# A three-layer interaction tower on one core: the loads and the factors at its head, rearranged

## The chip, the cores and the metric

The kernel runs on 1 core of one Trainium2 chip. The metric is the device time of one execution in microseconds (us), the median of 3 runs.

## The reference

For 512 rows, 40 embeddings of 16 numbers are gathered from 40 tables into `e` (512 x 40 x 16). Three layers follow, each of which multiplies its input with `e` and mixes the pairs with a kernel, and the sum of each layer's output over the 16 numbers goes on to a small network:

```
x = x0 = e
for k in (k0, k1, k2):                      # (128,40,40), (128,128,40), (128,128,40)
    x = einsum('bhd,bmd,ohm->bod', x, x0, k)
    outputs.append(sum(x, axis=-1))
z = concatenate(outputs, axis=1)            # 512 x 384
h = max([z, dense_ctx] @ W_top1 + b_top1, 0)
h = max(h @ W_top2 + b_top2, 0)
y = h @ W_top3
```

## The kernel before, in words

The engines' programs are written out by hand, each in its own order, and meet at semaphores. The 512 rows are 4 tiles of 128; a tile is 4 chunks of 512 columns (32 rows by 16 numbers each), 16 chunks in all. A chunk is worked through in 40 slots (`k` counts them in a tile, `s` in a chunk, `q` is the chunk in the tile, `t` the tile): 4 groups of 128 columns by 10 blocks of four fields.

- **Layer 2 fills the slots.** A slot on PE (L832) is three matmuls of 512 columns into one of four PSUM banks, 0 to 3: the rounded x1 by the rounded k1 (`x1h`, `k1h`), `x1h` by the rest of k1 (`k1l`), the rest of x1 (`x1l`) by `k1h`. The group of the slot picks its 128 columns of x1. Even slots are taken up by DVE (L702, L706, four fields each, into `acc`), odd slots by ACT (L530, into `acc` or into one of four buffers `tmp_z`, which POOL adds to `acc`, L412). A bank is written again four slots on, so a late taker holds PE. In slot 3 of each group DVE sums the last group's `acc` to `x2t` (L675), for which POOL's adds must be done.
- **Layer 3** is a contraction of `x2t` with `diag` after each group (L807), copied to `gsb` by ACT (L504), and once a tile, from slot 29 of its last chunk, 40 matmuls with `k2w` (L813). PE waits there (L844) for `s_tail`, which all eight late loads raise.
- **Layer 1 of the next chunk** lies between the slots at places from tables: the gathered embeddings are split into three bf16 parts (ACT L463 and L468, DVE L628 and L633), turned by 64 small transposes (PE L757, the item "T"), copied to `x0s` (ACT L471), spread to three copies (PE L774, the item "U1"), copied to `u1` (ACT L494); SP then makes shifted copies `v` by 21 DMAs (L330) and, after the item "PICK", the diagonal matrix `diag` by 8 (L337). DVE multiplies `u1` with seven of the `v` (L646) and PE sums the products with `k0w` in bank 4 (L798, two matmuls each). ACT rounds the result to `x1h` (L511) and DVE takes the rest (L661).
- **Layer 1 of the first chunk** has nothing to lie beside. Its seven factors are made by PE itself (`shifted`, L790), in turn in the two banks 5 and 6, so that factor i+2 waits for product i. Slot 0 waits for the whole of x1 (L823).
- **The head of the program.** SP loads the ids, `consts`, k0 and its turned copy, `mask`, and k1 in five parts of 512 KB (L318 to L320); then it waits for `x0t` and issues the 8 DMAs of `diag`, then k2 in one DMA of 2.5 MB (L355), the top network's weights in seven more (L356 to L363), and only then comes to the chunks. POOL issues one gather for each field (L377): 10 for chunk 0, 10 for chunk 1, `FIRST_AHEAD` = 6 more, and the rest between its adds at the slots of `EARLY_AT`. ACT rounds the parts of k1 (L452), four before chunk 0's embeddings and the fifth after `x0t`; DVE takes their rests (L618), the fourth before the seven products and the fifth behind them. PE runs 18 matmuls of no use (`warm`, L873) from the first part of k1 on, 3 more behind chunk 0's transposes and 4 more behind the first factor.
- **Chunk 1's embeddings.** ACT and DVE split them at once after x1 of chunk 0, ahead of slot 0 of their own programs (L573, L574, L737, L738). PE turns them behind slot 1 (`AT_TURN_1`), and makes the three copies behind slot 3 (`AT_U1_0`); the seven products follow at the slots of `AT_PAIRS_0`.

```
act.wait_ge(s_emb_first[c], QK * 16)             # L462, split0_first: all ten gathers of the chunk
if s == 0: pe.wait_ge(s_x1l, c + (BASE + 1))     # L822, L823
old = k - BLK_BANKS                              # L825: the slot four back must be taken
```

## Time and profile before

| | |
|---|---|
| median of 3 runs | 687.11 us (686.76 to 687.34) |
| the profiled execution, its own time | 686.99 us |
| its span | 684.9 us |
| PE busy, share of the span | 664.5 us, 97% |
| DVE, POOL, ACT busy | 548.8, 487.8, 455.7 us |
| bytes moved by DMA | 37.64 MB |

The profile is of one execution. Its span runs from the first to the last instruction; the profiled execution's own time is 2.1 us more. PE is busy nearly throughout, so an idle stretch of PE is what a change can take away; other engines' idle time costs nothing unless PE waits for it. The rows of the timeline give a start, a duration, the engine, the line and the operation, and in brackets the engine's idle time ahead of it with what ended it. Consecutive matmuls overlap in the rows: a slot's matmuls start 0.23 us apart at full clock, though each row has 0.39 us.

### The profile page before, as it was taken

What the parts mean: (1) busy time and instruction counts of PE and PEld (TensorE: products, weight loads), DVE (VectorE), ACT (ScalarE), POOL (GpSimd) and SP (SyncE); (2) the same over time, 40 slices, a digit from 0 to 9 for tenths busy, and PEclk for the clock granted to TensorE, in tenths of its full rate; (3) what the DMA queues carried; (4) which work ended last, traced back from release to release, by engine and by line L of the source; (5) the groups of instructions that cost most, each with busy time, mean ns of one, the idle gap of its engine ahead of it and who ended that gap; (6) DMA issues with size and microseconds to landing.
All of it is one profiled execution on the core that took longest, in us unless ns stands there. A gap on an engine that the chain in (4) does not pass through costs nothing.

```text
span 684.9 us, 11694 instructions
## 1 busy us (share of the span) xinstructions
PE 664.5 (97%) x3222; PEld 489.4 (71%) x3222; DVE 548.8 (80%) x1522; ACT 455.7 (67%) x1447; POOL 487.8 (71%) x427
## 2 busy tenths in 40 slices
PE   2889999999999999999999999999999999999998
PEld 1467777777887777777787777777787777777783
DVE  5578899989669898989669898989749898989910
ACT  3266867687466867777556876777557776768812
POOL 6779898878567788868657788878748564656710
PEclk9999999999999999999999999999999999999999
DMA  7362120203012030303103030302103020210000
GB/s 245 106 211 59 44 71 27 85 6 104 7 40 71 21 90 10 101 6 94 18 22 88 3 106 7 98 14 75 37 2 106 5 91 16 75 32 1 1 1 0
DMA packets 35399, 37.64 MB, mean 55 GB/s; under 512 B 17885, under 2 KB 21085, under 8 KB 35206
## 3 DMA queue, kind: packets, MB, share of 16 engines
q1 hardware_dynamic: 30214, 35.58, 16.3%
q0 software_dynamic: 5120, 1.32, 2.1%
q8 instruction: 25, 0.41, 0.2%
q14 instruction: 40, 0.33, 0.2%
HBM read 9.75 MB, written 0.00 MB: 14 GB/s over the span
## 4 chain that ended last, share of the span: by engine, by line
PE 94%; POOL 3%; DMA 1%; issue 1%; ACT 0%; DVE 0%; ACTq 0%; POOLq 0%
PE ps L832 66%; PE ps L798 13%; PE ps L813 5%; PE ps L807 5%; POOL emb_first L377 3%; PE ps L906 1%; DMA emb_first<-in_tables,rows_first 1%; PE ps L940 1%; PE ps L767 1%; PE ps L774 1%; PE ps L757 0%; PE ps L945 0%; DMA ids_first<-in_ids_first 0%; PE ps L782 0%; PE ps L911 0%
## 5 line engine op out<-in xcount | busy, mean ns | idle before, releaser
L412 POOL TENSOR_TENSOR acc<-acc,tmp_z 128x512 f32<-128x512 f32 x256 | 331.4, 1295 | 133.6 <-ACT tmp_z L530 124.1
L706 DVE SCALAR_TENSOR_TENSOR acc<-ps,x0t,acc 128x128 f32<-128x128 f32 x1152 | 322.8, 343 | 66.8 <-PE ps L832 64.7
L530 ACT ACTIVATE tmp_z<-ps,x0t 128x128 f32<-128x128 f32 x1024 | 293.5, 371 | 120.7 <-PE ps L832 119.6
L832 PE MATMUL ps<-k1h,x1h 128*128 128x512 f32 x640 | 306.4, 479 | 1.7 <-DVE x1l L661 1.7
L832 PE MATMUL ps<-k1l,x1h 128*128 128x512 f32 x640 | 253.6, 396 | 0.0
L832 PE MATMUL ps<-k1h,x1l 128*128 128x512 f32 x640 | 252.7, 395 | 0.0
L832 PEld LDWEIGHTS ps<-k1h,x1h 128*128 128x128 f32 x640 | 120.5, 188 | 54.5 <-DVE acc L706 22.4
L832 PEld LDWEIGHTS ps<-k1l,x1h 128*128 128x128 f32 x640 | 120.9, 189 | 40.9 <-issue 16.6
L832 PEld LDWEIGHTS ps<-k1h,x1l 128*128 128x128 f32 x640 | 120.7, 189 | 29.4
L383 POOL DMA_INDIRECT emb<-in_tables,rows_now x120 | 115.1, 959 | 20.1 <-POOL acc L412 8.3
L798 PE MATMUL ps<-p,k0w 120*128 120x512 f32 x224 | 114.5, 592 | 0.0
L530 ACT ACTIVATE acc<-ps,x0t 128x128 f32<-128x128 f32 x256 | 73.2, 370 | 42.9 <-PE ps L832 42.9
L675 DVE TENSOR_REDUCE x2t<-acc 128x128 f32<-128x768 f32 x65 | 98.7, 1519 | 2.8 <-issue 2.1
L646 DVE TENSOR_TENSOR p<-ps,v 120x512 f32<-120x512 f32 x105 | 71.5, 681 | 0.0
L504 ACT COPY gsb<-ps 128x328 f32<-128x328 f32 x65 | 49.7, 765 | 8.8 <-PE ps L807 8.7
L702 DVE TENSOR_SCALAR acc<-ps,x0t 128x128 f32<-128x128 f32 x128 | 38.9, 346 | 18.6 <-PE ps L832 18.6
L798 PEld LDWEIGHTS ps<-p,k0w 120*128 120x128 f32 x224 | 42.0, 189 | 11.8 <-DVE p L646 2.6
L377 POOL DMA_INDIRECT emb_first<-in_tables,rows_first x40 | 39.7, 993 | 10.3 <-issue 8.2
L807 PE MATMUL ps<-diag,x2t 128*128 128x328 f32 x130 | 46.4, 438 | 0.0
L813 PEld LDWEIGHTS ps<-gsb,k2w 128*128 128x128 f32 x320 | 40.4, 191 | 4.7 <-issue 2.9
L813 PE MATMUL ps<-gsb,k2w 128*128 128x128 f32 (+1 forms) x320 | 40.6, 277 | 0.0
L807 PEld LDWEIGHTS ps<-diag,x2t 128*128 128x128 f32 x130 | 24.4, 188 | 11.9 <-issue 7.2
(62 smaller groups left out, 189.1 us busy)
## 6 DMA issues: line engine op xcount, KB each, us to landing
v<-u SPq DMA_DIRECT2D x315, 80.0 KB
k1raw<-in_k SPq DMA_DIRECT2D x5, 512.0 KB, 9.4
k2w<-in_k SPq DMA_DIRECT2D x1, 2560.0 KB
diag<-x0t SPq DMA_DIRECT2D x128, 10.0 KB
emb<-in_tables,rows_now POOLq DMA_INDIRECT x120
w<-in_W_top SPq DMA_DIRECT2D x1, 768.0 KB
emb_first<-in_tables,rows_first POOLq DMA_INDIRECT x40, 2.5
consts<-in_consts SPq DMA_DIRECT2D x1, 564.0 KB, 4.1
```

What stands on the lines that cost most here:

```text
L377: nc.gpsimd.indirect_dma_start(emb_first[:, c % 2, k, :], None, t_["tables"], bass.IndirectOffsetOnAxis(ap=rows_first[:, c * QK + k:c * QK ...
L383: nc.gpsimd.indirect_dma_start(emb[:, k // QK, k % QK, :], None, t_["tables"], bass.IndirectOffsetOnAxis(ap=rows_now[:, k:k + 1], axis=0)) ...
L412: nc.gpsimd.tensor_tensor(acc[:, n % 2, ACC:, :], acc[:, n % 2, ACC:, :], tmp_z[:, (adds(k) - 1) % TMP_RING, :, :], ALU.add).then_inc(s_ad ...
L504: nc.scalar.copy(gsb[:, :, place * GB:(place + 1) * GB].rearrange("p m b -> p b m"), ps[:, MISC, 0:GB * (M + 1)].rearrange("p (b m) -> p b ...
L530: last_ = nc.scalar.activation(out[:, r, :], ps[:, k % BLK_BANKS, r * H:(r + 1) * H], ACT.Copy, scale=x0t[:, q % 2, n, m:m + 1])
L646: nc.vector.tensor_tensor(p1[:, at % P1_RING, :], straight, shifted, ALU.mult).then_inc(s_p1, 1)
L675: nc.vector.tensor_reduce(x2t[:, slot, :], acc[:, slot, :, :].rearrange("p r h -> p h r"), AX.X, ALU.add).then_inc(s_x2t, 1)
L706: nc.vector.scalar_tensor_tensor(out=out, in0=src, scalar=factor, in1=out, op0=ALU.mult, op1=ALU.add).then_inc(s_y4, 1)
L798: nc.tensor.matmul(ps[:, ACC1, :], k0w[:, i, :], p1[:, (K1B * q + i) % P1_RING, :], start=(i == 0), stop=(i == K1B - 1)).then_inc(s_mm1, 1)
L807: nc.tensor.matmul(ps[:, MISC, 0:GB * (M + 1)], x2t[:, (g - 1) % 2, :], diag[:, q % 2, n, :, :].rearrange("p b m -> p (b m)"), start=True, ...
L813: mm = nc.tensor.matmul(ps[:, bank, 0:n], k2w[:, m, :], gsb[:, m, 0:n], start=(m == 0), stop=(m == M - 1))
L832: mm = nc.tensor.matmul(ps[:, k % BLK_BANKS, :], x_[:, q % 2, cols], w_[:, R * b:R * (b + 1), :].rearrange("p m o -> p (m o)"), start=(i = ...
```

## The change

Six edits, all of which touch the first 40 slots or what comes ahead of them, but for where late loads are issued.

1. **k1's parts.** SP issues three parts of k1, waits until all ten gathers of chunk 0 have landed, and issues the last two. ACT rounds three parts ahead of chunk 0's embeddings and two after `x0t`; DVE takes the fourth rest after the third product and the fifth after the fifth.
2. **The late loads.** k2 comes in fifths on a semaphore of its own, two behind `diag` of chunks 1 and 2 and one behind that of chunk 3; the seven loads of the top network come behind the first chunk of tile 1. Layer 3 waits for k2 alone.
3. **Factors in five banks.** `V_BANKS` is (5, 6, 1, 2, 3): factors 1 to 4 are made in a row, factors 5 and 6 behind the first two pairs of layer 1. The 4 idle matmuls behind the first factor are gone.
4. **x1's first 128 columns lead.** ACT rounds them alone, DVE takes their rest alone, and slot 0 starts; ACT then rounds the other 384 columns, and DVE takes their rest in slot 2. Slot 10 waits for that.
5. **Chunk 1's turn.** Its split lies in slots 0 to 2 of ACT and DVE but for ACT's first piece, the transposes behind slot 4 (before: 1), the three copies behind slot 6 (before: 3), the seven products at 11 to 30 (before: 8 to 30).
6. **Gathers.** `FIRST_AHEAD` is 4, and two more gathers lie in the early slots.

```diff
--- before.py
+++ after.py
@@ -68,8 +68,8 @@
 AT_PAIRS = [5 + 4 * i for i in range(K1B)]
-AT_TURN_1, AT_U1_0 = 1, 3
-AT_PAIRS_0 = [8, 12, 15, 19, 23, 26, 30]
+AT_REST_1, AT_SPLIT_1, AT_SPLIT2_1, AT_TURN_1, AT_U1_0 = 0, 1, 2, 4, 6
+AT_PAIRS_0 = [11, 14, 17, 20, 23, 27, 30]
@@ -80,14 +80,14 @@
 GATHER_AT = [GATHER_FROM + j * 37 // 10 for j in range(HK)]
-FIRST_AHEAD = 6
-EARLY_AT = [1, 3, 5, 7] + [9 + j * 31 // 10 for j in range(QK + HK)]
+FIRST_AHEAD = 4
+EARLY_AT = [1, 3, 5, 7, 9, 11] + [13 + j * 29 // 10 for j in range(QK + HK)]
...
 WARM = 18
-KEEP_WARM = (3, 4)
+KEEP_WARM = 3
@@ -222,7 +222,7 @@
         ACC1, L3_BANK, U1_BANK, MISC = 4, 5, 6, 7
-        V_BANKS = (5, 6)
+        V_BANKS = (5, 6, 1, 2, 3)
@@ -315,9 +318,17 @@
             load(mask[:, :], "mask", s_mask)
-            for i in range(5):
+            def load_fifth(out, name, i, s):
                 m = slice(i * M // 5, (i + 1) * M // 5)
-                sp.dma_start(k1raw[:, m, :], t_["k1"][:, m, :]).then_inc(s_k1[i], 16)
+                sp.dma_start(out[:, m, :], t_[name][:, m, :]).then_inc(s, 16)
+            for i in range(3):
+                load_fifth(k1raw, "k1", i, s_k1[i])
+            sp.wait_ge(s_emb_first[0], QK * 16)
+            for i in range(3, 5):
+                load_fifth(k1raw, "k1", i, s_k1[i])
@@ -336,6 +347,17 @@
                     sp.dma_start(diag[rows, slot, :, b, 0:M], x0t[rows, slot, :, :]).then_inc(s_diag[slot], 16)
+            def load_top():
+                sp.dma_start(w1[:, :, :], t_["W_top1"][0:3 * P, :].rearrange("(k p) n -> p k n", p=P)
+                             ).then_inc(s_tail, 16)
+                load(w1d[:, :], "w1d", s_tail)
+                sp.dma_start(w2[:, :, :], t_["W_top2"].rearrange("(k p) n -> p k n", p=P)).then_inc(s_tail, 16)
+                load(w3[:, :], "w3", s_tail)
+                load(b1[:, :], "b1", s_tail)
+                load(b2[:, :], "b2", s_tail)
+                load(dense[:, :], "dense", s_tail)
@@ -346,21 +368,17 @@
                         spread((q + 1) % 2, misc_count(t, q, "PICK", 0))
+                    if t == 0 and q < 3:
+                        for i in range(2 * q, min(2 * q + 2, 5)):
+                            load_fifth(k2w, "k2", i, s_k2)
+                    if t == 1 and q == 0:
+                        load_top()
...
             spread(0, BASE + 2)
-            load(k2w[:, :, :], "k2", s_tail)
-            sp.dma_start(w1[:, :, :], t_["W_top1"][0:3 * P, :].rearrange("(k p) n -> p k n", p=P)
-                         ).then_inc(s_tail, 16)
-            load(w1d[:, :], "w1d", s_tail)
-            sp.dma_start(w2[:, :, :], t_["W_top2"].rearrange("(k p) n -> p k n", p=P)).then_inc(s_tail, 16)
-            load(w3[:, :], "w3", s_tail)
-            load(b1[:, :], "b1", s_tail)
-            load(b2[:, :], "b2", s_tail)
-            load(dense[:, :], "dense", s_tail)
@@ -451,7 +469,7 @@
                 nc.scalar.copy(k1h[:, m, :], k1raw[:, m, :]).then_inc(s_k1h, 1)
-            for i in range(4):
+            for i in range(3):
@@ -530,6 +548,8 @@
                         last_.then_inc(s_z4, 1)
+                    if t == 0 and k == AT_SPLIT_1:
+                        split1_first(1)
@@ -568,10 +588,13 @@
             took_pick(0, BASE, BASE + 2)
-            round_k1(4)
-            lead_x1(0, 0)
+            for i in range(3, 5):
+                round_k1(i)
+            act.wait_ge(s_mm1, K1B + BASE)
+            nc.scalar.copy(x1h[:, 0, 0:P], ps[:, ACC1, 0:P]).then_inc(s_x1h_first, 1)
+            act.wait_ge(s_x1l_first, 1)
+            nc.scalar.copy(x1h[:, 0, P:], ps[:, ACC1, P:]).then_inc(s_x1h, 1)
             split0_first(1)
-            split1_first(1)
@@ -582,7 +605,7 @@
             nc.scalar.copy(z3[:, (TILES - 1) * P:], ps[:, MISC, 0:P + LAG]).then_inc(s_z3, 1)
-            act.wait_ge(s_tail, 8 * 16)
+            act.wait_ge(s_tail, 7 * 16)
@@ -715,6 +738,13 @@
                             rest_x1(c + 1, (q + 1) % 2)
+                    if t == 0 and k == AT_REST_1:
+                        split_rest_first(1)
+                    if t == 0 and k == AT_SPLIT2_1:
+                        split2_first(1)
+                        dve.wait_ge(s_x1h, BASE + 1)
+                        nc.vector.tensor_tensor(x1l[:, 0, P:], ps[:, ACC1, P:], x1h[:, 0, P:].bitcast(F32),
+                                                ALU.subtract).then_inc(s_x1l, 1)
@@ -724,18 +754,18 @@
             split2_first(0)
-            rest_k1(3)
...
                     dve.wait_ge(s_took, BASE + 1)
-                multiply(i, u1[:, :], ps[0:KP, V_BANKS[i % 2], :])
-            rest_k1(4)
-            rest_x1(0, 0)
-            split_rest_first(1)
-            split2_first(1)
+                multiply(i, u1[:, :], ps[0:KP, V_BANKS[i % len(V_BANKS)], :])
+                if i in (2, 4):
+                    rest_k1(3 + i // 4)
+            dve.wait_ge(s_x1h_first, 1)
+            nc.vector.tensor_tensor(x1l[:, 0, 0:P], ps[:, ACC1, 0:P], x1h[:, 0, 0:P].bitcast(F32),
+                                    ALU.subtract).then_inc(s_x1l_first, 1)
@@ -785,9 +815,9 @@
             def shifted(i):
-                if i >= 2:
-                    pe.wait_ge(s_p1, BASE + i - 1)
-                nc.tensor.matmul(ps[0:KP, V_BANKS[i % 2], :], copies[:, (i + 1) * KP:(i + 2) * KP], x0s[:, 0:CH],
+                if i >= len(V_BANKS):
+                    pe.wait_ge(s_p1, BASE + i - len(V_BANKS) + 1)
+                nc.tensor.matmul(ps[0:KP, V_BANKS[i % len(V_BANKS)], :], copies[:, (i + 1) * KP:(i + 2) * KP], x0s[:, 0:CH],
@@ -819,7 +849,9 @@
                     g, n, b = k // BLOCKS, s // BLOCKS, k % BLOCKS
-                    if s == 0:
+                    if k == 0 and t == 0:
+                        pe.wait_ge(s_x1l_first, 1)
+                    elif s == 0 or (t == 0 and k == BLOCKS):
@@ -841,7 +873,7 @@
                         if s == AT_L3:
-                            pe.wait_ge(s_tail, 8 * 16)
+                            pe.wait_ge(s_k2, 5 * 16)
@@ -877,18 +909,18 @@
             turn_first(0, 0, s_turned)
-            warm(KEEP_WARM[0])
+            warm(KEEP_WARM)
...
             turn_back(0, BASE + 2)
-            warm(KEEP_WARM[1])
-            shifted(1)
+            for i in range(1, len(V_BANKS)):
+                shifted(i)
...
                 layer1(0, 0, i)
-                if i + 2 < K1B:
-                    shifted(i + 2)
+                if i + len(V_BANKS) < K1B:
+                    shifted(i + len(V_BANKS))```

In the order of the instructions, PE in layer 1 of chunk 0 stood so before (L782 is "PICK", L873 the idle matmuls, L790 a factor, L798 a pair of layer 1):

```order
L782 MATMUL ps<-pick,x0s 128x40 x4
L873 MATMUL ps<-k1h 128x512 x4
L790 MATMUL ps<-x0s,copies 120x512
L798 MATMUL ps<-p,k0w 128x512
L790 MATMUL ps<-x0s,copies 120x512
L798 MATMUL ps<-p,k0w 128x512
```

and stands so now (L812, L820 and L828 are the lines above):

```order
L812 MATMUL ps<-pick,x0s 128x40 x4
L820 MATMUL ps<-x0s,copies 120x512 x4
L828 MATMUL ps<-p,k0w 128x512
L820 MATMUL ps<-x0s,copies 120x512
L828 MATMUL ps<-p,k0w 128x512
L820 MATMUL ps<-x0s,copies 120x512
L828 MATMUL ps<-p,k0w 128x512 x5
```

Four factors stand ahead of the first pair, and the last five pairs have no factor between them.

DVE from chunk 0's products to slot 0 stood so before (L646 a product, L618 the rest of a part of k1, L661 the rest of x1, L628 and L633 chunk 1's split, L702 and L706 slot 0):

```order
L618 TENSOR_TENSOR k1l<-k1raw,k1h 128x1024
L646 TENSOR_TENSOR p<-u,ps 120x512 x7
L618 TENSOR_TENSOR k1l<-k1raw,k1h 128x1024
L661 TENSOR_TENSOR x1l<-ps,x1h 128x512
L628 TENSOR_TENSOR rest_first<-emb_first,parts_first 128x160
L633 TENSOR_TENSOR parts_first<-rest_first,parts_first 128x16x10
L702 TENSOR_SCALAR acc<-ps,x0t 128x128 x2
```

and stands so now, up to the end of slot 3:

```order
L669 TENSOR_TENSOR p<-u,ps 120x512 x3
L641 TENSOR_TENSOR k1l<-k1raw,k1h 128x1024
L669 TENSOR_TENSOR p<-u,ps 120x512 x2
L641 TENSOR_TENSOR k1l<-k1raw,k1h 128x1024
L669 TENSOR_TENSOR p<-u,ps 120x512 x2
L767 TENSOR_TENSOR x1l<-ps,x1h 128x128
L725 TENSOR_SCALAR acc<-ps,x0t 128x128 x2
L729 SCALAR_TENSOR_TENSOR acc<-ps,x0t,acc 128x128 x2
L651 TENSOR_TENSOR rest_first<-emb_first,parts_first 128x160
L729 SCALAR_TENSOR_TENSOR acc<-ps,x0t,acc 128x128 x4
L656 TENSOR_TENSOR parts_first<-rest_first,parts_first 128x16x10
L746 TENSOR_TENSOR x1l<-ps,x1h 128x384
```

Both rests of k1 moved in between the products, and chunk 1's split moved behind the products of slots 0 and 2.

## Rows read from the trace of the kernel before

**Rows 1.** The page: PE's busy time, share of the span and instructions.

```profile
PE 664.5 (97%) x3222; PEld 489.4 (71%) x3222; DVE 548.8 (80%) x1522; ACT 455.7 (67%) x1447; POOL 487.8 (71%) x427
```

**Rows 2.** The chain of waits, 12 to 48 us: start, duration, what.

```profile
28.36 7.14 DMA emb_first<-in_tables,rows_first
```

**Rows 3.** The timeline of PE: chunk 0's head, slots 0 to 10, and chunk 1.

```profile
13.05 6.95 PE L873 MATMUL ps<-k1h 128*128 128x512 f32 x18 [13.05 <-ACT k1h L452]
...
19.93 0.65 PE L757 MATMUL ps<-ident_b,parts_first 32*32 32x32 bf16 x64
...
22.59 1.17 PE L873 MATMUL ps<-k1h 128*128 128x512 f32 x4
...
29.21 2.07 PE L798 MATMUL ps<-p,k0w 120*128 120x512 f32 x4
32.93 0.48 PE L832 MATMUL ps<-k1h,x1h 128*128 128x512 f32 x1 [1.66 <-DVE x1l L661]
...
37.26 0.91 PE L757 MATMUL ps<-ident_b,parts_first 32*32 32x32 bf16 x64 [2.68 <-DVE parts_first L633]
38.10 0.50 PE L832 MATMUL ps<-k1h,x1h 128*128 128x512 f32 x1
...
46.13 0.39 PE L832 MATMUL ps<-k1h,x1h 128*128 128x512 f32 x1
...
48.42 1.02 PE L798 MATMUL ps<-p,k0w 120*128 120x512 f32 x2
...
49.51 0.40 PE L832 MATMUL ps<-k1l,x1h 128*128 128x512 f32 x1
...
75.75 0.39 PE L832 MATMUL ps<-k1h,x1h 128*128 128x512 f32 x1
...
84.14 0.62 PE L832 MATMUL ps<-k1h,x1h 128*128 128x512 f32 x1
```

**Rows 4.** The timeline of DVE: first and seventh product, what follows, slot 23's sum.

```profile
22.52 0.69 DVE L646 TENSOR_TENSOR p<-u,ps 120x512 f32<-120x512 f32 x1 [1.64 <-ACT u L494]
...
29.41 0.69 DVE L646 TENSOR_TENSOR p<-u,ps 120x512 f32<-120x512 f32 x1 [0.39 <-PE ps L790]
30.01 1.22 DVE L618 TENSOR_TENSOR k1l<-k1raw,k1h 128x1024 fp32r<-128x1024 f32 x1
...
36.06 0.42 DVE L628 TENSOR_TENSOR rest_first<-emb_first,parts_first 128x160 f32<-128x160 f32 x1 [3.39 <-ACT parts_first L463]
...
43.68 1.13 DVE L706 SCALAR_TENSOR_TENSOR acc<-ps,x0t,acc 128x128 f32<-128x128 f32 x4
...
60.40 1.55 DVE L675 TENSOR_REDUCE x2t<-acc 128x128 f32<-128x768 f32 x1 [0.55 <-DVE acc L706]
```

**Rows 5.** The timeline of ACT: chunk 0's split, `x0t`, k1's last part, x1.

```profile
18.10 0.47 ACT L463 CAST parts_first<-emb_first 128x160 bf16<-128x160 f32 x1 [0.75 <-DMA emb_first<-in_tables,rows_first]
...
22.84 0.29 ACT L500 COPY x0t<-ps 128x160 f32<-128x160 f32 x1 [0.41 <-PE ps L782]
23.02 1.05 ACT L452 CAST k1h<-k1raw 128x1024 fp32r<-128x1024 f32 x1
31.36 0.59 ACT L511 CAST x1h<-ps 128x512 fp32r<-128x512 f32 x1 [7.29 <-PE ps L798]
```

**Rows 6.** PE's windows: stretch, length, busy (matmuls), granted clock, DMA share, GB/s.

```profile
39.20:42.20 3.00, 3.00 (x9) 0.50 1.00 280
```

**Rows 7.** The timeline of SP: k2's load, and chunk 1's shifted copies.

```profile
28.48 0.58 SPq L304 DMA_DIRECT2D k2w<-in_k  x1
...
41.92 16.16 SPq L330 DMA_DIRECT2D v<-u  x21
```

**Rows 8.** The tile `emb_first`, 0 to 40 us: its gathers from issue to landing.

```profile
DMA to landing us min/median/max: 2.2/3.5/7.4
```

**Rows 9.** The timeline of POOL: chunk 0's tenth gather; slot 19's add.

```profile
15.37 1.12 POOL L377 DMA_INDIRECT emb_first<-in_tables,rows_first  x1 [0.30 <-issue]
...
59.04 1.28 POOL L412 TENSOR_TENSOR acc<-acc,tmp_z 128x512 f32<-128x512 f32 x1
```

4 lines of the change are left out of this document (added).

## The prediction, on record before the changed kernel was run

> **What bounds the kernel now.** I read the page first: PE is busy for 664.5 of 684.9 us [rows 1], so only idle or slow PE time can be won. Then I read PE's timeline against itself. A chunk whose slots run unhindered is the measure: chunk 1 starts at 75.75 and its slot 10 at 84.14, 8.39 us for ten slots with one layer 1 pair among them [rows 3]. In chunk 0 slot 0 starts at 32.93 and slot 10 at 46.13, 13.20 us [rows 3]. After slot 10 the chunk holds the same matmuls whether it is chunk 0 or 1, so whatever the change does must show in two numbers: when slot 0 starts, and how long slots 0 to 9 take.
>
> A layer 1 pair costs 0.86 us: the row before it starts at 48.42, the second matmul of the next slot at 49.51, and 0.23 of the 1.09 us is that slot's first matmul [rows 3]. Chunk 0 has no pair in its first ten slots, but one transpose item of 0.65 us [rows 3], so unhindered they would take 8.39 - 0.86 + 0.65 = 8.2 us. They take 5.0 us more. The timeline says where: PE sat idle for 2.68 us ahead of the transposes at 37.26, which waited for DVE's split of chunk 1 [rows 3]. That split waited in turn for the last gather of chunk 1, issued at 28.36 and landed 7.14 us later [rows 2], while gathers of that stretch landed in 2.2 us at best and 3.5 in the median [rows 8]. It was overtaken: k2's 2.5 MB were issued at 28.48 [rows 7]. And from 39.2 to 42.2 PE ran at half the clock (granted 0.50), nine matmuls in 3.0 us [rows 6], which costs 1.5 us. The rest, 0.8 us, is slow transposes and matmuls at the edges of it.
>
> **Part A: chunk 0's start.** The tenth gather of chunk 0 was issued at 15.37 [rows 9] and ACT could start at 18.10 [rows 5], 2.7 us later, with k1's parts in flight beside it. With two parts held back it may land in 2.2 us [rows 8], 0.5 earlier. But PE's 18 idle matmuls last until 20.00, and the transposes started at 19.93 [rows 3]; since matmuls overlap, the next one could start at 19.6 at the earliest. I take 0.3 (between 0 and 0.5). The first product moves from 22.52 [rows 4] to 22.2.
>
> **Part B: layer 1 of chunk 0.** Before, seven products ran from 22.52 to 30.10, 1.08 us apart once running: each product waited for a factor, each factor for a product [rows 4], and the second factor stood behind 1.17 us of idle matmuls [rows 3]. The last four matmuls ended at 31.28 [rows 3], 1.18 us after the last product. Now the factors are there, and DVE sets the pace. Its steps back to back are 0.60 for a product (29.41 to 30.01) and 1.2 for a rest of k1 [rows 4]: 3 products, a rest, 2, a rest, 2 are 7 x 0.60 + 2 x 1.2 = 6.6 us, so from 22.2 to 28.8, the last result at 28.9. PE has seven pairs of 0.86 and two factors of about 0.2, 6.4 us; pair 6 can start with its product at 28.3, pair 7 at 29.15, and with 1.18 behind that layer 1 ends at 30.3. ACT is ready for the two roundings of k1 at 22.8 and takes 1.05 each [rows 5], so the first is there when DVE comes to it at 24.0, if the data is. The two parts are issued at about 17.7, with little else in flight; by the gathers' median of 3.5 us [rows 8], and 1.5 more for the second, they land at 21 and 23, and the second is wanted only at 23.9. The slowest gather's 7.4 us would make the first 2 us late, which is the rare end. Gain by here 1.0 us, A included (bounds: 0.4 if PE's pairs and DVE's rests do not mesh, 1.3 if the pairs follow each other without a gap).
>
> **Part C: from layer 1 to slot 0.** Before: 31.28 to 32.93, 1.65 us, of which ACT's 0.59 and DVE's 0.69 (as a product) for 512 columns [rows 4, 5]. For 128 columns ACT's nearest row is 160 columns in 0.29 [rows 5]; for DVE I take 0.32, between a quarter and a half of 0.69. With the same 0.37 between them it is 0.98. Slot 0 starts at 31.3 instead of 32.93: **1.65 us** (bounds 1.0 and 2.1).
>
> **Part D: slots 0 to 9.** Chunk 1's last gather is issued at about 28.2 and lands by 31 (2.2 to 3.5 us), about when ACT asks for it: behind the 384 columns, at 31.5. Then slots and split share the engines. DVE gets slot 0 at 32.2 (a slot's result is there 0.9 us after its start, three matmuls 0.23 apart and the last 0.4 long), four steps in 1.1 us [rows 4]; the first rest of the split, 0.42 [rows 4]; slot 2, 1.0; the last piece, some 0.4. That makes 35.1. ACT's piece between them is done at 34.4, behind slot 1. PE ends slot 4 at 34.9 and turns chunk 1 at 35.2: a wait of 0.3 to 0.4 us instead of 2.68. Behind it DVE has the 384 columns (0.55) and the sum of slot 3 (1.5 [rows 4]) and takes slot 4 at 37.0 to 38.0, which slot 8 needs at 38.7; slot 6 is taken by 39.7, slot 10 needs it at 39.9. So slots 0 to 9 take 8.2 + 0.4 = 8.6 us instead of 13.2: **4.6 us** (bounds: 5.0 without any wait, 2.5 with a second late buffer and a half-clock stretch). This counts the clock as full: the idle time ahead of it shrinks from 1.66 and 2.68 us [rows 3] to about 1 and 0.4.
>
> **What costs nothing.** POOL issues two gathers more in the early slots, about 1.1 us; before, slot 19's add ended at 60.32 [rows 9] and DVE's sum waited for it until 60.40, having idled 0.55 us [rows 4], with no wait of PE behind. Now the same add ends some 2.5 us behind PE's slot 23 instead of 1.8; DVE idles 1.1 us there, and PE's four banks cover this just about. If not, it costs up to 0.7. Two fifths of k2 go out behind `diag`; 21 DMAs for the shifted copies take 16.16 us from 41.92 [rows 7], and 8 for `diag` at the same 0.77 make 22 us of a chunk of 37, so some 12 us are to spare for two fifths or the seven top loads. The first product of chunk 1 now comes 3.7 us behind `u1`; its three DMAs take 2.3 us to issue, so it may be late by some tenths on DVE, not on PE. Layer 3's wait for k2 comes over 130 us later.
>
> **The sum.** 1.65 + 4.6 = 6.2 us against the profiled execution's 686.99: **680.8 us**. The median of the runs, 687.11, is 0.1 above that execution, which I leave out.
>
> **The rivals.**
> - *The clock falls once more* (0.13). The 4 idle matmuls are gone, and PE still waits before slot 0 and behind slot 4. A stretch like the one of 39.2 to 42.2 costs 1.5 us [rows 6]: 682.3. Against it: the idle time ahead of that one was over four times as long.
> - *POOL or a bank holds PE* (0.12). The densest stretch of DVE is slots 2 to 8; each late bank moves all that follows. With 0.7 for the add above and as much for slots 8 and 10: 682.2.
> - *The gather is late anyway* (0.05): if k2 was not what delayed it, the transposes wait as before for a landing at 28.2 + 7.1 = 35.3, the split ends near 37, and of D only 2.6 us are left: 682.8.
> - *Slower* (0.03). The clock falls already around 22 and does not rise until PE works without gaps. At half clock the 6.4 us of layer 1 and 8.2 us of slots 0 to 9 take up to 14.6 us more, of which the loop's old waits no longer hide any: 687.0 - 6.2 + 14.6 = 695.4. It decides from 12.4 us at half clock on, since half of it is loss. Against it: the one fall behind the warm-up came after waits of 1.66 and 2.68 us within 6 us [rows 3, 6], and nothing like them stands in layer 1 now. *TensorE: Matmul & The Clock Gate* of the Trainium skill (section "Loop structure matters more than you think") holds that the loop nest decides the clock, and that matmuls which wait between bursts run cold; by that rule taking idle matmuls out of a stretch with waits speaks against this change, and the time would be this rival's. The trace agrees that a fall came behind a long wait [rows 3, 6]; the waits left are shorter.
>
> **How the numbers follow.** The forecast has 0.67: A to D within their bounds, 680.0 to 681.8. The next three, 0.30 together, lie at 682.2 to 682.8 and less if they come in part, more if two meet. The range 679.8 to 683.2 leaves out the slower rival and the doubled cases. About 0.2%, 1.4 us, is what a measurement of this kernel can tell from no change; every case but the slower one gains over 3 us. Faster 0.96, within 0.2% 0.01, slower 0.03.
>
> **What would show it.** In the new profile: slot 0 near 31.3; slot 10 near 39.9; the last gather of chunk 1 lands within 3.5 us; ahead of the transposes PE idles under 0.5 us; granted clock 1.00 from 31 to 45; chunk 1 starts near 69.6, 6.2 us earlier, and this lead is the same at the end. A lead that shrinks between chunk 1 and the end would mean that a load issued later holds somebody. The forecast is wrong if slot 0 starts after 32 (k1's parts or DVE's order), or if slots 0 to 9 take over 9.5 us.

## The result and the profile after

The changed kernel takes **683.46 us** (median of 4 runs, 683.43 to 684.07), the kernel before beside it 687.23 (4 runs, 686.76 to 687.89): ratio 0.9947, 95% interval 0.9929 to 0.9964. The medians are 3.77 us apart. The profiled execution took 684.07 us (span 681.9), 2.92 us less than that of before (686.99), which is less than half of the 6.2 us that the prediction worked out from that execution. The gain is real, and both 680.8 and the whole range up to 683.2 lie below the result.

The kernel before has two kinds of runs, and this matters below. In the five sessions of the experiments 80 of its 145 runs had a mean granted clock of 1.000 and a median of 684.8 to 685.2 us by session; the other 65 had 0.998 or less and a median of 687.2 to 687.6. The profiled execution was of the second kind (clock 0.998), and by their times the runs ahead of the prediction were too. All four runs of the changed kernel were at 1.000.

The page of the kernel after, PE's row, against [rows 1]:

```profile
PE 663.2 (97%) x3218; PEld 487.6 (72%) x3218; DVE 548.3 (80%) x1523; ACT 454.4 (67%) x1448; POOL 488.6 (72%) x427
```

The timeline of PE after (L905 idle matmuls, L787 transposes, L820 a factor, L828 a pair of layer 1, L864 a slot, L837 the contraction), against [rows 3]:

```profile
13.82 6.73 PE L905 MATMUL ps<-k1h 128*128 128x512 f32 x18 [13.82 <-ACT k1h L470]
20.62 0.65 PE L787 MATMUL ps<-ident_b,parts_first 32*32 32x32 bf16 x64
...
26.55 4.87 PE L828 MATMUL ps<-p,k0w 120*128 120x512 f32 x10
32.30 0.47 PE L864 MATMUL ps<-k1h,x1h 128*128 128x512 f32 x1 [0.88 <-DVE x1l L767]
...
36.09 0.89 PE L787 MATMUL ps<-ident_b,parts_first 32*32 32x32 bf16 x64
...
39.67 0.79 PE L837 MATMUL ps<-diag,x2t 128*128 128x328 f32 x2 [0.20 <-ACT u L512]
...
41.70 0.40 PE L864 MATMUL ps<-k1h,x1h 128*128 128x512 f32 x1
...
58.99 1.13 PE L828 MATMUL ps<-p,k0w 120*128 120x512 f32 x2 [0.34 <-DVE p L669]
...
71.95 0.39 PE L864 MATMUL ps<-k1h,x1h 128*128 128x512 f32 x1
...
87.64 1.13 PE L828 MATMUL ps<-p,k0w 120*128 120x512 f32 x2 [0.25 <-DVE p L669]
```

Slot 0 starts at 32.30 (forecast 31.3), slot 10 at 41.70 (39.9), chunk 1 at 71.95 (69.6). The wait of 2.68 us ahead of the transposes is gone, and two waits stand where there were none: at 58.99 in slot 27 of chunk 0 and at 87.64 in slot 17 of chunk 1.

The windows after, the stretch of [rows 6] (stretch, length, then the busy time of PE, of PE's weight loads, of DVE, ACT and POOL, each with its number of instructions, then granted clock, DMA share, GB/s):

```profile
39.20:42.20 3.00, 2.80 (x13) 2.03 (x12) 2.40 (x9) 2.38 (x8) 2.80 (x4) 1.00 0.21 61
```

The clock is full where it was 0.50, and the DMA engines are busy for 0.21 of it instead of all of it.

The timelines of DVE and of ACT after, from the first product on (L669 products, L641 rests of k1, L698 the sum of a group, L594 x1's first 128 columns, L481 chunk 1's split, L512 the copy out of bank 6), against [rows 4, 5]:

```profile
23.43 1.88 DVE L669 TENSOR_TENSOR p<-u,ps 120x512 f32<-120x512 f32 x3 [2.96 <-ACT u L512]
...
28.69 1.28 DVE L669 TENSOR_TENSOR p<-u,ps 120x512 f32<-120x512 f32 x2
31.75 0.29 DVE L767 TENSOR_TENSOR x1l<-ps,x1h 128x128 fp32r<-128x128 f32 x1 [1.78 <-ACT x1h L594]
...
56.78 1.55 DVE L698 TENSOR_REDUCE x2t<-acc 128x128 f32<-128x768 f32 x1 [1.34 <-issue]
58.24 0.69 DVE L669 TENSOR_TENSOR p<-ps,v 120x512 f32<-120x512 f32 x1
...
85.44 1.55 DVE L698 TENSOR_REDUCE x2t<-acc 128x128 f32<-128x768 f32 x1 [1.24 <-issue]
```

```profile
18.81 0.48 ACT L481 CAST parts_first<-emb_first 128x160 bf16<-128x160 f32 x1 [2.50 <-DMA emb_first<-in_tables,rows_first]
...
31.45 0.27 ACT L594 CAST x1h<-ps 128x128 fp32r<-128x128 f32 x1 [5.53 <-PE ps L828]
32.07 0.48 ACT L596 CAST x1h<-ps 128x384 fp32r<-128x384 f32 x1 [0.36 <-DVE x1l L767]
32.45 0.47 ACT L481 CAST parts_first<-emb_first 128x160 bf16<-128x160 f32 x1
...
38.92 0.60 ACT L512 COPY u<-ps 120x512 f32<-120x512 f32 x1
```

The timeline of POOL after, from slot 3's add on (L430 an add, L395 a gather), against [rows 9]:

```profile
29.90 0.94 POOL L395 DMA_INDIRECT emb_first<-in_tables,rows_first  x1 [0.30 <-issue]
...
37.11 1.31 POOL L430 TENSOR_TENSOR acc<-acc,tmp_z 128x512 f32<-128x512 f32 x1
38.58 0.96 POOL L395 DMA_INDIRECT emb_first<-in_tables,rows_first  x1 [0.16 <-POOL acc L430]
...
54.44 0.96 POOL L395 DMA_INDIRECT emb_first<-in_tables,rows_first  x1 [0.16 <-POOL acc L430]
55.42 1.27 POOL L430 TENSOR_TENSOR acc<-acc,tmp_z 128x512 f32<-128x512 f32 x1
```

Read the three together at 55 to 59 us. POOL goes from add to gather to add without a pause from 37.11 on; the add of slot 19 ends at 56.69. DVE's sum of the group (56.78) needs that add and starts 0.09 us behind it, after DVE has idled 1.34 us. Behind the sum stands a product of layer 1 (58.24), and PE, which follows its own order, waits 0.34 us for this product at 58.99 after it had run out of slots it could do. PE's row names DVE; the cause is POOL, two queues away.

Where the 2.92 us come from, by the starts of PE's slots (us, differences of starts). The runs named are the profiles of the experiments below.

| | before | forecast | after | after, run again |
|---|---|---|---|---|
| first idle matmul | 13.05 | | 13.82 | 14.38 |
| first product to slot 0 | 10.41 | 9.1 | 8.87 | 8.92 |
| slot 0 | 32.93 | 31.3 | 32.30 | 32.55 |
| slots 0 to 9 | 13.20 | 8.6 | 9.40 | 9.17 |
| slots 10 to 39 | 29.62 | 29.6 | 30.25 | 29.93 |
| chunk 1 | 37.41 | 37.4 | 37.94 | 37.93 |
| chunk 2 | 37.46 | 37.5 | 37.76 | 37.75 |
| chunk 3 | 45.55 | 45.55 | 45.55 | 45.55 |
| slot 0 to tile 1 | 163.24 | 158.6 | 160.90 | 160.33 |

Slots 0 to 9 win 3.80 and slots 10 to 119 give 1.46 back: 2.34. The head adds 0.63, which makes 2.97 by the start of tile 1 and 2.92 at the end. The start of the first idle matmul, for which k1's first part must have landed and been rounded, lay between 13.05 and 14.38 us in the profiles of this study, so the heads of two profiles compare to some tenths only; the last row of the table is free of it and repeats better.

### The profile page after: what moved, and what is told of

Its sections match the earlier page's. It is cut to its first block, busy times and chain, and to the rows that moved or that the text cites. A ratio compares the mean times of both kernels' runs of the same rounds, so it can differ in the third digit from the quotient of the medians.

```text
span 681.9 us, 11692 instructions
## 1 busy us (share of the span) xinstructions
PE 663.2 (97%) x3218; PEld 487.6 (72%) x3218; DVE 548.3 (80%) x1523; ACT 454.4 (67%) x1448; POOL 488.6 (72%) x427
## 4 chain that ended last, share of the span: by engine, by line
PE 88%; POOL 8%; issue 2%; ACT 0%; DMA 0%; DVE 0%; POOLq 0%; DVEq 0%; ACTq 0%
PE ps L864 61%; PE ps L828 13%; PE ps L843 5%; POOL emb_first L395 5%; PE ps L837 5%; POOL acc L430 2%; PE ps L938 1%; PE ps L972 1%; PE ps L797 1%; POOL emb L401 0%; PE ps L804 0%; DMA ids_first<-in_ids_first 0%; PE ps L977 0%; PE ps L812 0%; DVE p L669 0%
## 5 line engine op out<-in xcount | busy, mean ns | idle before, releaser
L430 POOL TENSOR_TENSOR acc<-acc,tmp_z 128x512 f32<-128x512 f32 x256 | 331.3, 1294 | 129.7 <-ACT tmp_z L548 120.4
L729 DVE SCALAR_TENSOR_TENSOR acc<-ps,x0t,acc 128x128 f32<-128x128 f32 x1152 | 323.1, 345 | 62.9 <-PE ps L864 60.4
L864 PE MATMUL ps<-k1h,x1h 128*128 128x512 f32 x640 | 305.9, 478 | 0.9 <-DVE x1l L767 0.9
L864 PE MATMUL ps<-k1l,x1h 128*128 128x512 f32 x640 | 253.1, 396 | 0.0
L864 PE MATMUL ps<-k1h,x1l 128*128 128x512 f32 x640 | 252.4, 394 | 0.0
L864 PEld LDWEIGHTS ps<-k1h,x1h 128*128 128x128 f32 x640 | 120.3, 188 | 53.5 <-DVE acc L729 21.6
L864 PEld LDWEIGHTS ps<-k1l,x1h 128*128 128x128 f32 x640 | 120.7, 189 | 40.7 <-issue 16.6
L864 PEld LDWEIGHTS ps<-k1h,x1l 128*128 128x128 f32 x640 | 120.4, 188 | 29.2
L828 PE MATMUL ps<-p,k0w 120*128 120x512 f32 x224 | 114.4, 593 | 0.8 <-DVE p L669 0.6
L698 DVE TENSOR_REDUCE x2t<-acc 128x128 f32<-128x768 f32 x65 | 98.9, 1521 | 6.1 <-issue 4.7
L669 DVE TENSOR_TENSOR p<-ps,v 120x512 f32<-120x512 f32 x105 | 71.8, 684 | 0.0
L725 DVE TENSOR_SCALAR acc<-ps,x0t 128x128 f32<-128x128 f32 x128 | 38.9, 346 | 20.2 <-PE ps L864 20.1
L828 PEld LDWEIGHTS ps<-p,k0w 120*128 120x128 f32 x224 | 42.0, 189 | 13.8 <-DVE p L669 3.8
L395 POOL DMA_INDIRECT emb_first<-in_tables,rows_first x40 | 40.9, 1023 | 10.1 <-issue 7.6
L837 PE MATMUL ps<-diag,x2t 128*128 128x328 f32 x130 | 46.5, 439 | 0.2 <-ACT u L512 0.2
L837 PEld LDWEIGHTS ps<-diag,x2t 128*128 128x128 f32 x130 | 24.4, 189 | 12.4 <-issue 7.8
```

The source lines that it names most:

```text
L395: nc.gpsimd.indirect_dma_start(emb_first[:, c % 2, k, :], None, t_["tables"], bass.IndirectOffsetOnAxis(ap=rows_first[:, c * QK + k:c * QK ...
L430: nc.gpsimd.tensor_tensor(acc[:, n % 2, ACC:, :], acc[:, n % 2, ACC:, :], tmp_z[:, (adds(k) - 1) % TMP_RING, :, :], ALU.add).then_inc(s_ad ...
L669: nc.vector.tensor_tensor(p1[:, at % P1_RING, :], straight, shifted, ALU.mult).then_inc(s_p1, 1)
L698: nc.vector.tensor_reduce(x2t[:, slot, :], acc[:, slot, :, :].rearrange("p r h -> p h r"), AX.X, ALU.add).then_inc(s_x2t, 1)
L729: nc.vector.scalar_tensor_tensor(out=out, in0=src, scalar=factor, in1=out, op0=ALU.mult, op1=ALU.add).then_inc(s_y4, 1)
L828: nc.tensor.matmul(ps[:, ACC1, :], k0w[:, i, :], p1[:, (K1B * q + i) % P1_RING, :], start=(i == 0), stop=(i == K1B - 1)).then_inc(s_mm1, 1)
```

## The experiments

Unless said otherwise an edit is made to the changed kernel, and *body* is slot 0 to tile 1 in the profile. Ratios are to the kernel before in the same session; that one has both kinds of runs in every session, which widens all intervals. The changed kernel itself was run again in experiment 1 alone, so a time set against its 683.78 from another experiment is from another session; the runs of the kernel before at clock 1.000 had medians of 684.91, 685.24, 685.18, 684.81 and 684.94 us in experiments 1 to 5.

**1. POOL: fewer gathers early, and the first contraction freed.** `sparse` starts every third slot; `gfree` lets the first contraction wait for its own bank alone and not for bank 6 to be copied out; the third has both; the fourth is the changed kernel once more.

```diff
-EARLY_AT = [1, 3, 5, 7, 9, 11] + [13 + j * 29 // 10 for j in range(QK + HK)]
+EARLY_AT = [1, 4, 7, 10, 13, 16] + [19 + j * 28 // 10 for j in range(QK + HK)]
```
```diff
-                bank_free(value)
+                bank_free(value if free is None else free)
...
-                            contract(t, g, t * TG + (BASE + g + 1), value)
+                            contract(t, g, t * TG + (BASE + g + 1), value, BASE + MISC0 + 1 if t == g == 0 else None)
```

> The changed kernel with three gathers fewer on POOL between slots 1 and 19 of the first chunk (places 1, 4, 7, 10, 13, 16, then 19 + 2.8 j). Theory A (POOL paces slots 3 to 30 of chunk 0 and still holds chunks 1 and 2): slot 19's add ends about 3 us earlier, slot 27 to 28 takes 1.9 instead of 2.5 us, slot 17 to 18 of chunks 1 and 2 takes 1.9 instead of 2.4 and 2.15; in all 1.3 to 1.5 us less than the changed kernel, about 682.1. Rival B (what is lost behind slot 10 is DVE, which has the seven products packed closer): no change, 683.4 to 683.6.

> The changed kernel, in which the first contraction (behind slot 7) no longer waits until ACT has taken u1, since it writes another bank. Both theories: slot 8 starts 0.5 us earlier than slot 7 + 1.63. Theory A: POOL's adds end where they did, so the lead is gone by slot 28 and the time stays within 0.2 us of the changed kernel (683.3 to 683.5). Rival B: the lead is kept, 0.5 us less, 682.9.

> Both edits, fewer early gathers and the free contraction. Theory A: with POOL out of the way the 0.5 us of the contraction counts in full: 1.4 + 0.5 = 1.9 us less than the changed kernel, 681.5. Rival B: 0.5 us less, 682.9, the same as the contraction alone.

> The changed kernel as it is, on the same chip as the three beside it. Both theories: 683.4 to 683.6, and slot 0 between 31.6 and 32.3: the head of its profiled execution lay 0.6 to 0.8 us later than that of before from the landing of consts and of k1's first part on, ahead of every edit, and the three other runs were 0.6 us shorter.

| | us (12 runs) | ratio, 95% | slots 0-9 | 10-39 | chunk 1 | chunk 2 | body |
|---|---|---|---|---|---|---|---|
| e1_sparse | 684.35 | 0.9970 (0.9955 to 0.9985) | 9.18 | 29.64 | 38.31 | 38.13 | 160.81 |
| e2_gfree | 683.78 | 0.9960 (0.9945 to 0.9975) | 8.77 | 30.31 | 37.93 | 37.72 | 160.28 |
| e3_sparse_gfree | 683.78 | 0.9961 (0.9944 to 0.9978) | 8.74 | 29.97 | 38.31 | 38.12 | 160.69 |
| e4_again | 683.78 | 0.9963 (0.9949 to 0.9977) | 9.17 | 29.93 | 37.93 | 37.75 | 160.33 |

The sparse table takes the wait of slot 27 away (slot 27 takes 1.86 us as before, against 2.48 and 2.15), which shows that POOL made it; but chunks 1 and 2 lose 0.4 more each, in slot 7 of both, since the gathers left over then stand there. So its time fits neither expectation: 682.1 if POOL sets the pace, 683.4 to 683.6 if not, and 684.35 measured. That POOL holds slot 27 rests on the slots. Freeing the contraction wins its 0.4 us in slots 0 to 9 and loses 0.3 to 0.4 of them in slots 10 to 39. PE's timeline of e2_gfree shows the first, against 39.67 above:

```profile
38.88 0.71 PE L837 MATMUL ps<-diag,x2t 128*128 128x328 f32 x2
```

No idle time stands ahead of it; its slots 0 to 9 take 8.77 us. So 8.77 is what they take unhindered, not the 8.2 of the prediction: the item of 64 transposes costs 0.80 us there (slot 4 to 5 takes 1.50 against 0.70), and its row's 0.65 is shorter than its cost.

Who takes the 0.4 back? With the sparse table it is not POOL: e3_sparse_gfree was to show the 0.4 in full (681.5) and took 683.78. Its timeline of DVE has the first product of chunk 1 waiting for the shifted copies:

```profile
43.58 0.69 DVE L669 TENSOR_TENSOR p<-ps,v 120x512 f32<-120x512 f32 x1 [1.16 <-DMA v<-u]
```

In e2_gfree this wait is 1.34 us; in both profiles of the changed kernel the product starts without one. The slots come 0.4 us earlier, but ACT's copy to `u1`, behind which SP issues the copies, does not (6.4 us behind slot 0 in e2_gfree and in e4_again). The prediction had said of this product that it might be late "on DVE, not on PE"; here PE's slots 15 to 18 take 5.01 us, against 4.65 in e1_sparse, and so give back 0.36 of the 0.44 won before.

**2. Undoing one part at a time.** k1's last fifths without the wait for the gathers; the late loads back behind `diag` of chunk 0; two banks and the 4 idle matmuls again; and the kernel before, profiled once more.

```diff
-            sp.wait_ge(s_emb_first[0], QK * 16)
```
```diff
+            load(k2w[:, :, :], "k2", s_k2)
+            load_top()
             all_tiles(tile)
```
```diff
-        V_BANKS = (5, 6, 1, 2, 3)
+        V_BANKS = (5, 6)
...
+            warm(4)
             for i in range(1, len(V_BANKS)):
                 shifted(i)
```

> The changed kernel without SP's wait: all five parts of k1 go out at the start, as before; the order of the roundings stays. The forecast's part A: the tenth gather lands 0.5 us later against its issue and slot 0 starts 0.3 us later. Rival: the gathers are paced by POOL's own issue, so that slot 0 is within 0.1 us of the changed kernel's measured from k1's first part. Theory A (POOL paces): whichever it is, the time stays within 0.3 us of the changed kernel, 683.8.

> The changed kernel with k2 in one load and the seven top loads at the head again, behind the first spread. If the last gather of chunk 1 was late because of them, it lands 6 to 7 us after its issue again, ACT's first piece of chunk 1 is 3.5 us later, PE waits 2.5 us ahead of the transposes of slot 4, slots 0 to 10 take 11.5 us or more, and the time is 1.5 to 2.5 us above the changed kernel, 685.3 to 686.3, since POOL's hold of 1.4 us swallows a part. If not: 683.8.

> The changed kernel with the factors in two banks and the 4 idle matmuls ahead of the second factor, as before; the two rests of k1 stay between the products. Forecast's part B: layer 1 takes 7.58 + 2.4 = 10 us from the first product to the last instead of 6.1, slot 0 starts 2 to 2.5 us later. Theory A: POOL is then no longer the pace, so the time rises by what exceeds its hold of 1.4 us: 684.5 to 685.

> The kernel before, once more, for its trace. Its runs fall in two groups, 684.1 to 685.9 us with a mean clock of 1.000 and 686.4 to 688.7 with 0.998 or less; the profile that the forecast was made from had 0.998. Theory C (half of what the forecast counted is there only when the clock falls): a run with clock 1.000 has slots 0 to 10 some 2 us shorter than 13.2 and ends near 685; then the change is worth 1 us beside such a run. Rival D (the two groups differ elsewhere): slots 0 to 10 take 13.2 us at either clock.

*k1 at once*: 683.63 (683.35 to 684.23, 11 runs), ratio 0.9964 (0.9952 to 0.9975), body 160.33: the same as the changed kernel. Part A is worth nothing. ACT's first split came 2.66 and 3.10 us behind the issue of the tenth gather in the two profiles of the changed kernel and 2.67 without the wait, so the tenth gather landed no sooner with k1's fifths held back.

*Two banks*: 684.84 (683.78 to 686.03, 12 runs), 0.9980 (0.9967 to 0.9994). Slot 0 starts at 33.60, 1.05 to 1.30 later than in the two profiles of the changed kernel, the body is 160.32, unchanged, and the time 1.2 us above that of *k1 at once*, beside which it ran (expected were 2 to 2.5 us at slot 0 and 684.5 to 685). What is won ahead of slot 0 is kept to the end: POOL swallows none of it.

*Loads early* has two kinds of runs: 8 of 683.64 to 685.06 us at clock 1.000, and 4 of 687.31 to 688.17 at 0.995 to 0.998, with 2.2 us of nothing between them; median 684.60, ratio 0.9994 (0.9977 to 1.0012). Of all other variants only three had runs under 1.000 (1, 1 and 2 of 12), and these lay 0.8 to 1.3 us above the rest of their kind, not 3.7. The profiled run is of the first kind. The second profile of the kernel before (687.43 us, clock 0.998) shows what [rows 2, 7] showed: the chain of waits has the twentieth gather of POOL, the last of chunk 1, in flight for over 7 us,

```profile
28.73 7.12 DMA emb_first<-in_tables,rows_first
```

and its SP timeline k2's load 0.06 us behind that gather's issue (the fields of the row are as in [rows 7]):

```profile
28.79 0.58 SPq L304 DMA_DIRECT2D k2w<-in_k  x1
```

In the profiled run of the loads-early kernel the twentieth gather was issued at 28.64 and k2 at 29.20 (POOL and SP, its timeline):

```profile
28.64 0.95 POOL L392 DMA_INDIRECT emb_first<-in_tables,rows_first  x1 [0.30 <-issue]
```
```profile
29.20 0.58 SPq L307 DMA_DIRECT2D k2w<-in_k  x1
```

0.56 us ahead it was in time: ACT took chunk 1's embeddings at 32.32 without waiting. 0.12 and 0.06 us ahead it was not. So the kernel before holds a race between the two, lost in its profiles. POOL's and SP's starts move by tenths from run to run, which fits that the same kernel runs either way; no lost run of the loads-early kernel was profiled, so for those four this is inferred from their clock and time. What sets the outcome is argued from three profiles and not shown: they differ in more than the gap between the two issues. The median of the four lies 0.8 us above that of the lost runs of the kernel before, too few to call a cost.

With the race won the early loads still cost something. The eight runs at clock 1.000 have a median of 684.25, 0.6 above *k1 at once*, and in the profile slots 10 to 39 take 30.57 instead of 29.93, the body 161.03 instead of 160.33. DVE's timeline shows where: k2 and the top network's weights are still in flight (DMA share 0.94 from 31 to 44 us, against 0.15), and the first product of chunk 1 waits for the shifted copies.

```profile
45.12 0.69 DVE L666 TENSOR_TENSOR p<-ps,v 120x512 f32<-120x512 f32 x1 [1.75 <-DMA v<-u]
```

**3. The late loads alone, and the two parts left.** The kernel before with the late loads as changed and nothing else; x1 in one piece; chunk 1's turn at its old slots, with its split ahead of slot 0 again; and a table with gathers in groups behind each group's last slot. The core of the four edits, in this order:

```diff
+                    if t == 0 and q < 3:
+                        for i in range(2 * q, min(2 * q + 2, 5)):
...
+                    if t == 1 and q == 0:
+                        load_top()
```
```diff
-            nc.scalar.copy(x1h[:, 0, 0:P], ps[:, ACC1, 0:P]).then_inc(s_x1h_first, 1)
...
+            lead_x1(0, 0)
```
```diff
-AT_REST_1, AT_SPLIT_1, AT_SPLIT2_1, AT_TURN_1, AT_U1_0 = 0, 1, 2, 4, 6
-AT_PAIRS_0 = [11, 14, 17, 20, 23, 27, 30]
+AT_REST_1, AT_SPLIT_1, AT_SPLIT2_1, AT_TURN_1, AT_U1_0 = 0, 1, 2, 1, 3
+AT_PAIRS_0 = [8, 12, 15, 19, 23, 26, 30]
...
```
```diff
-FIRST_AHEAD = 4
-EARLY_AT = [1, 3, 5, 7, 9, 11] + [13 + j * 29 // 10 for j in range(QK + HK)]
+FIRST_AHEAD = 5
+EARLY_AT = [1] + [10 * g + x for g in range(10) for x in (9, 10, 11, 13) if g < 4 or x < 13]
```

> The kernel before with the change's part 2 alone: k2 in fifths and the seven top loads behind later spreads. Theory C' (the two groups of the kernel before are a race of chunk 1's last gather with k2's load, lost in the slower group): no run with a clock under 1.000, the last gather lands within 3.5 us, PE waits under 1 us ahead of the transposes, and all runs lie where the faster half of before lies, 684.2 to 685.7, median 684.9. Rival (the stall is no matter of k2's load): the runs stay in two groups, median 686 to 687.

> The changed kernel with x1 of chunk 0 rounded in one piece of 512 columns ahead of slot 0. Forecast's part C: slot 0 starts 0.65 to 0.75 us later against the end of layer 1, slots 0 to 10 take the same or 0.3 less, as DVE has 384 columns fewer behind slot 2. Since POOL falls behind only from slot 3 on, nothing swallows it: 684.2 to 684.5 beside 683.8 of the changed kernel.

> The changed kernel with chunk 1's split ahead of slot 0 of ACT and DVE, its transposes behind slot 1 and the three copies behind slot 3, as before. With the gather in time the split takes 1.6 us from ACT's 384 columns on, PE reaches the transposes 1.4 us after slot 0: a wait of 0.5 to 1.2 us there, and slots 0 and 2 are taken up to 1 us later, so slots 0 to 10 take 9.5 to 10.3 us instead of 9.2. The contraction's wait for u1 is gone (0.4). In all 683.8 to 684.6. If the place of the turn were what removed the 2.7 us wait, slots 0 to 10 would take over 11.5 us and the time 686.

> The changed kernel with five gathers ahead and the others at places where POOL has no add to give: behind slots 9, 10, 11 (and 13 in the first four groups) of every ten, after the last add of a group. Theory A: the adds of slots 3 to 9 run without a gather between them, so the sums of slots 13, 23, 33 and on wait less: slot 27 to 28 takes 1.9 us, slot 17 to 18 of chunks 1 and 2 takes 1.9, and no new wait appears; chunks 1 and 2 take 37.4 each; 1.1 us less than the changed kernel, 682.7. If the number of gathers in each ten slots is what counts and not their place: waits of the same sum appear elsewhere and the time stays 683.8.

| | us (12 runs) | ratio, 95% | slot 0 | slots 0-9 | 10-39 | chunk 1 | chunk 2 | body |
|---|---|---|---|---|---|---|---|---|
| g1_before_loads_late | 684.33 | 0.9984 (0.9974 to 0.9993) | 33.80 | 8.77 | 30.45 | 37.41 | 37.47 | 159.65 |
| g2_x1_whole | 684.47 | 0.9978 (0.9965 to 0.9992) | 33.59 | 9.17 | 29.93 | 37.93 | 37.73 | 160.31 |
| g3_turn_early | 684.48 | 0.9983 (0.9970 to 0.9996) | 32.27 | 9.33 | 30.87 | 37.91 | 37.74 | 161.40 |
| g4_grouped | 684.94 | 0.9993 (0.9982 to 1.0003) | 32.65 | 9.18 | 29.88 | 39.12 | 37.96 | 161.69 |

The late loads alone settle the race: all 12 runs are between 683.5 and 685.1 us, eleven of them at clock 1.000. Their slots 0 to 9 take 8.77 us with the transposes still behind slot 1, so moving chunk 1's turn (the fifth edit) was not needed for that; the gather is simply there. The body is 1.25 us shorter than that of the changed kernel's first profile, 0.68 than its second. This kernel lacks the 1.5 us of the head (10.41 us from the first product to slot 0, as before), and is still only 0.5 to 0.9 us behind the changed kernel's medians of other sessions. x1 whole is 0.7 us above the changed kernel of experiment 1; the kernel before was 0.3 slower beside it than in experiment 1, so the part is worth 0.4 to 0.7. Its head is 0.8 longer (9.69 us from the first product to slot 0), and slot 0 waits 1.66 us for the rest of x1, as before, instead of 0.88; with the old turn slots 10 to 39 take 0.6 to 0.9 more. Grouped gathers were to be the better table and are the worse one: three in a row behind a group's last slot stand ahead of the next group's adds, for which that group's sum waits, and slot 17 of chunk 1 takes 1.06 us more than before.

**4. The table by itself, both ways, and a denser one.** The changed kernel with the table of before; the same with the contraction freed; the kernel before with late loads and the *new* table; and the changed kernel with a gather every 2.5 slots from slot 12 on. The first diff is that of the old table, which the third kernel has in reverse; the second that of the dense one.

```diff
-FIRST_AHEAD = 4
-EARLY_AT = [1, 3, 5, 7, 9, 11] + [13 + j * 29 // 10 for j in range(QK + HK)]
+FIRST_AHEAD = 6
+EARLY_AT = [1, 3, 5, 7] + [9 + j * 31 // 10 for j in range(QK + HK)]
```
```diff
-EARLY_AT = [1, 3, 5, 7, 9, 11] + [13 + j * 29 // 10 for j in range(QK + HK)]
+EARLY_AT = [1, 3, 5, 7, 9, 11] + [12 + j * 25 // 10 for j in range(QK + HK)]
```

> The changed kernel with the gather table of before (FIRST_AHEAD 6, EARLY_AT 1, 3, 5, 7, then every 3.1 slots). If the new table makes the waits in chunks 1 and 2, slots 17 to 18 of chunk 1 (0.53) and the late slot of chunk 2 (0.3) are back at 1.86, chunk 1 takes 37.4 us instead of 37.94, chunk 2 37.45. Two more gathers stand ahead of slot 3's add, so POOL's adds start some 0.6 later and slot 27 may wait as long as in the changed kernel (2.5 us) or 0.5 more. Time 0.5 to 0.9 below the changed kernel's, near 683.2. If the waits come from the other edits, chunks 1 and 2 stay at 37.9 and 37.75.

> The same, and the first contraction does not wait for bank 6. If contraction and table account for what the changed kernel's slots lose against the kernel with late loads alone, slots 0 to 9 take 8.8 us and chunks 1 and 2 as in the one with the old table; the start of tile 1 comes 0.8 to 1.3 before the changed kernel's, measured from the start of PE's idle matmuls, and the time is 682.5 to 683.2, the fastest of all. If the adds of POOL swallow the 0.4, slots 10 to 39 take 0.4 more and it equals the one with the old table.

> The kernel before with the late loads and the new gather table. If the table makes the waits, chunk 1 takes 37.9 instead of 37.41 and chunk 2 37.75 instead of 37.47, and the time is 0.6 to 0.9 above that of late loads alone (684.3), near 685. If it needs the other edits too, nothing moves.

> The changed kernel with the early gathers every 2.5 slots instead of every 2.9, one more for every 20 slots. If POOL's pace sets the waits, slot 27's is 0.5 to 1.1 longer and chunk 1 and 2 lose 0.5 us or more on top of what they lose now, until the gathers are through earlier: 684.5 to 686. If POOL has slack, as the prediction said, it equals the changed kernel.

| | us (runs) | ratio, 95% | slots 0-9 | 10-39 | chunk 1 | chunk 2 | body |
|---|---|---|---|---|---|---|---|
| h1_old_table | 683.80 (8) | 0.9960 (0.9945 to 0.9975) | 9.18 | 30.82 | 37.42 | 37.43 | 160.40 |
| h2_old_table_gfree | 684.44 (12) | 0.9966 (0.9952 to 0.9981) | 8.76 | 31.20 | 37.41 | 37.47 | 160.39 |
| h3_late_new_table | 685.85 (12) | 0.9996 (0.9983 to 1.0010) | 8.75 | 31.27 | 37.95 | 37.74 | 161.26 |
| h4_dense | 686.66 (10) | 1.0002 (0.9989 to 1.0016) | 9.16 | 30.23 | 39.83 | 38.82 | 163.59 |

For chunks 1 and 2 this is the cause, shown both ways. Taken out of the changed kernel, the new table takes its waits in chunks 1 and 2 along (37.94 and 37.76 become 37.42 and 37.43). Put beside the late loads alone it brings them (37.41 and 37.47 become 37.95 and 37.74), and that kernel is 1.5 us slower than without it (685.85 against 684.33; my expectation was 0.6 to 0.9). Of the 1.6 us by which its body is longer, 0.8 lie in chunks 1 and 2 and 0.8 in slot 27 of chunk 0 (3.52 us against 2.68). The dense table, one gather more for every 18 slots, is 2.9 us above the changed kernel; slot 7 of chunks 1 and 2, where the changed kernel waits for nothing, takes 1.3 and 1.4 us more. Its timeline of DVE has the sum of slot 13 of chunk 1 waiting longer too (1.24 above):

```profile
86.12 1.53 DVE L698 TENSOR_REDUCE x2t<-acc 128x128 f32<-128x768 f32 x1 [1.37 <-issue]
```

The old table has its price in the changed kernel: slots 10 to 39 take 0.6 to 0.9 more, since two more gathers stand ahead of slot 3's add and slot 17 takes 2.31 us instead of 1.00. The timeline of h1_old_table, POOL (the late add) and PE (who waits):

```profile
38.24 1.29 POOL L430 TENSOR_TENSOR acc<-acc,tmp_z 128x512 f32<-128x512 f32 x1
```
```profile
48.48 0.82 PE L837 MATMUL ps<-diag,x2t 128*128 128x328 f32 x2 [0.42 <-DVE x2t L698]
49.51 0.50 PE L864 MATMUL ps<-k1h,x1h 128*128 128x512 f32 x1 [0.21 <-DVE acc L729]
```

Freeing the contraction moved nothing in the body (160.39 against 160.40): its 0.4 us are swallowed in slot 17, where DVE has waited 1.16 us for the shifted copies and 1.16 for POOL's add. My expectation that h2 would be the fastest fell.

**5. Neither loss.** The first ten early gathers as in the changed kernel, the rest 3.1 slots apart as before; and the same with the contraction freed.

```diff
-EARLY_AT = [1, 3, 5, 7, 9, 11] + [13 + j * 29 // 10 for j in range(QK + HK)]
+EARLY_AT = [1, 3, 5, 7, 9, 11] + [13 + j * 31 // 10 for j in range(QK + HK)]
```

> The changed kernel, its early gathers from slot 13 on every 3.1 slots as before instead of every 2.9, the first ten as they are. The waits in chunks 1 and 2 go as with the old table (chunks 37.42 and 37.43 instead of 37.94 and 37.76), and slots 17 to 18 of chunk 0 stay at 1.0, since no gather more stands ahead of slot 3's add: slots 10 to 39 take 29.6 to 30.0 instead of 30.8. Slot 0 to tile 1 takes 159.7 to 160.0 us, 0.9 to 1.2 less than in the changed kernel's profile, and the time is near 682.7, the fastest so far. If a wait comes back elsewhere in slots 10 to 39, it is 683.3.

> The same with the first contraction free of bank 6's wait. Slots 0 to 9 take 8.8 instead of 9.2. If this 0.4 is kept, 682.3; if POOL swallows it in slots 10 to 39, as in the three kernels before, slots 0 to 39 take the same together as without it, and so does the kernel.

i1_table31: 683.02 us (682.53 to 683.48, 9 runs), ratio 0.9959 (0.9944 to 0.9974); slots 0 to 9 take 9.41, 10 to 39 29.63, chunk 1 37.42, chunk 2 38.13, body 160.14. i2_table31_gfree: 682.92 (682.40 to 683.48, 8 runs), 0.9962 (0.9945 to 0.9978); 8.77, 30.03, 37.41, 38.14, body 159.90. Slot 27 and chunk 1 are cured as expected. Freed, the contraction again loses its 0.4 us in slots 15 to 18 (5.04 against 4.65), where DVE waits 1.19 us for the shifted copies. DVE's sum of slot 23 in i1_table31 hardly waits, against 1.34 above:

```profile
55.56 1.50 DVE L698 TENSOR_REDUCE x2t<-acc 128x128 f32<-128x768 f32 x1 [0.36 <-DVE acc L729]
```

But a wait of 0.77 us comes in slot 7 of chunk 2, which the expectation had not. The two are the lowest times of the study. They ran on the chip of experiment 1, in another session; the kernel before had 684.91 us there and 684.94 here in its runs at clock 1.000, so the changed kernel's 683.78 may be set beside them: 0.8 us less, the size that the bodies give (0.2 to 0.8 for i1_table31, 0.4 to 1.0 for i2_table31_gfree). By ratio (0.9959 against 0.9963, both 0.0015 wide to a side) it is not told apart.

## Why the prediction was wrong

- **What bounds the kernel** held: only PE's idle and half-clock time was won, and chunk 3 and all behind it take what they took. The two numbers it named, slot 0 and slots 0 to 9, were too few. "After slot 10 the chunk holds the same matmuls" is true and does not say that PE gets them without a wait.
- **Part A** (0.3 us, bounds 0 and 0.5) was 0. The first product came at 23.43 instead of 22.2; 0.77 of this is the later start of the idle matmuls, which the change does not touch, and holding back k1's fifths brought nothing. Slot 0 at 32.30 is past the 32 that the prediction named as its sign of being wrong, though not by the cause that it named with it (k1's parts or DVE's order).
- **Parts B and C** held, by their own measure: without the late start. From the first product to slot 0 the forecast had 9.1 us, the trace 8.87. ACT took 0.27 and DVE 0.29 for the 128 columns, PE waited 0.88 us instead of 1.66, and experiments 2 and 3 price the parts at 1.2 and 0.4 to 0.7 us of time.
- **Part D**, slots 0 to 9, was 4.6 in the forecast and 3.80 in the profile, 4.03 in the second. The mechanism was right: gather in time, no fall of the clock, transposes without the long wait. Two terms were mis-sized. Unhindered, the slots take 8.77 and not 8.2. A part of this is a slip in the sum: 0.86 was taken off for the layer 1 pair, but only 0.63 of it lies ahead of chunk 1's slot 10 (slot 9 takes 1.33 us instead of 0.70), the rest behind it. 0.15 more is the transposes, and 0.2 are spread over the other slots. And the first contraction stands behind the copy out of bank 6, which ACT finished at 39.52 (0.60 from 38.92): 0.4 us, which the prediction did not list, because it followed DVE through these slots and ACT only up to the split. Of these 0.4 us little was to be had: freed, they went into the wait for the shifted copies. In the profiled run 0.2 come on top, ahead of the transposes.
- **"What costs nothing" is the step that failed.** It had POOL's two more gathers covered by PE's four banks "just about", with up to 0.7 us if not, and only for slot 19's add. The lateness itself it had right: the add ends 2.57 us behind the start of PE's slot 23 (forecast 2.5) and DVE idles 1.34 us (1.1). But the cover is not there: PE does not wait for a bank but for a product of layer 1 that stands behind the sum in DVE's program. It is not one place, either: the new spacing of 2.9 slots instead of 3.1 makes POOL late again in chunks 1 and 2. 0.3 to 0.6, 0.5 and 0.3 us, together 1.1 to 1.5, were counted as 0. The sentence "this lead is the same at the end" fell with it, though the sign by which it would be seen to fail, a lead that shrinks behind chunk 1, was named, for the late loads rather than for POOL.
- **The sum.** 6.2 was forecast and 2.92 measured, profile to profile. The 3.3 between them are 1.0 of the head (all of it and a little more the later first product), 0.8 of slots 0 to 9, 1.5 of slots 10 to 119.
- **The base.** The forecast set its gain against an execution that had lost the race. Against the runs that had not, about 684.9, the changed kernel's 683.78 is 1.1 us less, below the 0.2% that the prediction took as the least that can be told. The rest, 2.3 of the 3.4 us between 683.78 and the lost runs of that session (687.17), is that the race cannot be lost any more, and for that the late loads alone are enough. The three runs ahead of the prediction gave no sign of it.
- **The rivals.** *The clock falls once more* did not come: 1.00 in the stretch of [rows 6], and a mean of 1.000 in all 16 runs of the changed kernel. *TensorE: Matmul & The Clock Gate* of the Trainium skill, section "Loop structure matters more than you think", holds that the loop nest decides whether matmuls stay warm, and that long waits between them make them run cold. The trace agrees with this much: the clock was 0.50 behind a wait of 2.68 us, and stayed at 1.00 with the idle matmuls gone and waits of 0.88 and 0.20 us left. *POOL or a bank holds PE* (0.12, 682.2) is what happened, in kind; it was priced at two waits of 0.7 us within chunk 0, and given a fifth of the chance of the forecast. *The gather is late anyway* is refuted: the last gather of chunk 1 was issued at 29.90 and ACT took the embeddings at 32.45 without waiting; it was k2's load that delayed it before, issued 0.12 us behind it on another engine. *DMA: Bandwidth & Descriptors* of the same skill, section "Issuing engines are not separate DMA queues", holds that transfers run on the same 16 engines whichever engine starts them; the trace fits that, with DMA share 0.99 from 31 to 36 us before and 0.06 after, and the gather late in the first. *Slower* did not come.

What stays open: where the late loads win in runs of the kernel before that did not lose the race (684.33 against 685.2 at clock 1.000 in the same session, and no profile of such a run; the wait for the shifted copies in the loads-early kernel shows one way), what decides the race, and which gather makes the wait in slot 7 of chunk 2 of the last two kernels. That it depends on where a gather falls between the last add of a group and its sum, besides their number, is argued from the six tables and not shown.

## What to carry to other kernels

Time won ahead of the first slot was kept here (1.2 us by the factors' banks); time won among slots that other engines already work beside was kept only as far as those engines came earlier too. So follow the busiest helper's queue (here POOL, at work from 37 us to 66 without a pause of its own) through the next hundred slots before an edit to it is costed at nothing, follow its lateness through the engine between, and follow the transfers that the moved work needs. A stall behind a transfer that was issued within tenths of a microsecond of its rival can go either way from run to run, so take the times of the kernel before from many runs, and count the gain against both outcomes. Cost an item by how much later the next one starts with it than without it, not by its row's own length.

## What the hardware showed unexpectedly

- A gather with k2's load 0.06 and 0.12 us behind it, on another engine, landed after 7.12 and 7.14 us. With 0.56 us between them it was in time for ACT at 32.32, at most 3.7 us after its issue at 28.64, with the same 2.5 MB behind it. Three profiles of two kernels show this; that the gap decides is not shown.
- With those loads still in flight the first three shifted copies were there for DVE 5.9 us after SP began to issue them (39.18 to 45.12), and 4.2 us or less without (39.21 to 43.42, *k1 at once*).
- Behind the loss come a wait of 2.68 us and a stretch of 3 us at the lower of TensorE's two clock levels (granted 0.50, 1.2 GHz). In the profiles of the changed kernel, of *loads early* and of the late loads alone, all without that wait, the granted clock was 1.00 from 31 to 44 us, with the 4 idle matmuls of the head (the last) and without.
- A matmul item of 64 transposes of 32 columns, 0.65 us long by its row, moved the next slot by 0.80 us.
